# Layer 1 feed-forward cycles: half of the coupling moves from VectorE to ScalarE, and TensorE gets small identity matmuls

**Profiler page.** One profiled execution on the slowest core, in us unless ns is written; L12 is line 12 of the kernel. 1 busy time (PEld: TensorE's weight loads), 2 busy tenths in 40 slices (PEclk: granted clock), 3 DMA queues, 4 the chain that ended last, 5 costly groups with the idle time before them and its releaser, 6 DMA issues.

```text
span 375.0 us, 5747 instructions
## 1 busy us (share of the span) xinstructions
PE 345.5 (92%) x2019; PEld 245.0 (65%) x2019; DVE 291.2 (78%) x637; ACT 230.7 (62%) x323; POOL 66.6 (18%) x108
## 2 busy tenths in 40 slices
PE   0899999999998786997979999999999999999996
PEld 0576868778783221594437777777777778885655
DVE  3759787677754499775699999899989998639763
ACT  1354434334307655656597888888888888655461
POOL 3470010010001000047022300403242214001000
PEclk9999999999999999999998999999999999999999
DMA  6500000000000000000000000000000000000101
GB/s 186 146 3 2 0 3 1 2 0 2 0 2 0 1 0 0 2 1 2 0 0 2 1 0 2 0 0 0 0 0 0 0 0 2 0 3 0 30 28 56
DMA packets 10100, 4.43 MB, mean 12 GB/s; under 512 B 4056, under 2 KB 9952, under 8 KB 10080
## 3 DMA queue, kind: packets, MB, share of 16 engines
q1 hardware_dynamic: 9360, 4.10, 4.0%
q10 hardware_dynamic: 720, 0.07, 0.1%
HBM read 3.12 MB, written 1.05 MB: 11 GB/s over the span
## 4 chain that ended last, share of the span: by engine, by line
PE 78%; DVE 11%; ACT 7%; issue 2%; DMA 1%; POOL 0%; DVEq 0%
PE b L1505 15%; PE sc L1487 13%; PE b L1298 8%; PE turn L1496 7%; PE sc L1273 7%; PE sc L1546 3%; PE turn L1563 2%; PE b L1563 2%; DVE nrm L801 2%; PE turn L1285 2%; PE b L1285 2%; DVE band L983 1%; PE turn L1246 1%; PE b L1546 1%; DVE st L788 1%
## 5 line engine op out<-in xcount | busy, mean ns | idle before, releaser
L1505 PE MATMUL b<-v,pT 128*128 128x128 f32 x512 | 63.4, 278 | 0.0
L1505 PEld LDWEIGHTS b<-v,pT 128*128 128x128 f32 x512 | 60.8, 195 | 0.6 <-issue 0.5
L1046 DVE TENSOR_SCALAR band<-scores 128x2048 uint8<-128x2048 f32 (+1 forms) x51 | 57.0, 1172 | 1.3 <-ACT scores L650 1.3
L1487 PE MATMUL sc<-ybuf,qbuf 128*128 128x512 f32 x120 | 54.0, 592 | 0.0
L650 ACT ACTIVATE scores<-sc 128x1024 f32<-128x1024 f32 x32 | 32.6, 1024 | 18.9 <-PE sc L1487 15.9
L1496 PEld LDWEIGHTS turn<-ident,probs 128*128 128x128 f32 x256 | 30.0, 144 | 11.9 <-issue 7.4
L1298 PE MATMUL b<-v,pT 128*128 128x128 f32 x272 | 36.3, 280 | 1.0 <-DVE pT L897 0.9
L1496 PE MATMUL turn<-ident,probs 128*128 128x128 f32 x256 | 34.1, 277 | 3.2 <-ACT pT L704 1.6
L1487 PEld LDWEIGHTS sc<-ybuf,qbuf 128*128 128x128 f32 x120 | 21.8, 190 | 22.5 <-issue 22.5
L1098 DVE CUSTOM_DVE_ANT_0 probs<-mult,scores 128x2048 f32<-128x2048 uint8 x16 | 36.4, 2274 | 0.0
L704 ACT ACTIVATE pT<-turn 128x1024 f32<-128x1024 f32 x32 | 32.7, 1022 | 6.0 <-PE turn L1496 6.0
(11 more groups left out here) (268 smaller groups left out, 601.3 us busy)
## 6 DMA issues: line engine op xcount, KB each, us to landing
xres<-in_L_attn_x SPq DMA_DIRECT2D x4, 256.0 KB, 7.4
out<-xres SPq DMA_DIRECT2D x4, 256.0 KB, 2.3
wmod<-in_L_wmod SPq DMA_DIRECT2D x2, 192.0 KB, 5.3
wmod<-in_L_wmod SPq DMA_DIRECT2D x1, 384.0 KB, 7.5
wfc_raw<-in_L_ffn_w_fc SPq DMA_DIRECT2D x4, 64.0 KB
wpr_raw<-in_L_ffn_w_proj SPq DMA_DIRECT2D x1, 256.0 KB
wqkv<-in_L_attn_W_qkv SPq DMA_DIRECT2D x1, 192.0 KB, 4.4
wqkv_raw<-in_L_attn_Wq SPq DMA_DIRECT2D x1, 64.0 KB, 3.3
```

Source lines behind the costliest of these rows:

```text
L1046: last = nc.vector.tensor_scalar(steps8[:, k, a:b], scores[:, u, a:b], BAND_EDGES[k] / SCALE1, float(BAND_FLIPS[k]), ALU.is_ge, ALU.mult)
L1487: last = mm(bank[c], qbuf[:, u, :], kT[:, c * C:(c + 1) * C], start=True, stop=True)
L1505: last = mm(bank[6 + u][:, 0:P], pT[:, k // TPC, k % TPC, :], v[:, k, :], start=(k == 0), stop=(k == T - 1))
```

**Timings so far.**

| what | value |
|---|---|
| median of 3 executions | 380.05 us |
| the three | 380.05, 380.06, 376.93 us |
| the profiled execution, its own time | 376.94 us |
| span of the profiled execution | 375.0 us |
| whole span, busy: TensorE / VectorE / ScalarE | 92% / 78% / 62% |
| 129 to 138 us, busy: TensorE / VectorE / ScalarE | 7.04 / 8.19 / 4.66 us of 9 |
| granted TensorE clock in 120 to 160 us | 1.00 |
| granted TensorE clock in 180 to 200 and 200 to 205 us | 0.95 and 0.87 |
| TensorE idle for the new state (line 986) before its layer 1 | 0.93 us at 132.03, 0.93 us at 134.09, 0.94 us at 145.40, 0.93 us at 147.46 |
| VectorE's work in one cycle, 128x512 each | 4 couplings of 0.54 us, 4 gains and 4 new states of 0.69 us, 4 pairs of loss operations of 1.29 us |
| one 128x512 activation on ScalarE | 0.69 us |
| pitch of a 128-column identity product on TensorE (lines 1408 and 1409, 154.82 to 155.04) | 0.22 us |

**Reference program.**

```python
gf = global_net(x.mean(axis=1))          # once: layers 128-64-32-1, sigmoid
out = x
for _ in range(3):
    tf = sigmoid(gelu(gelu(gelu(out @ w1 + b1) @ w2 + b2) @ w3 + b3) @ w4 + b4)
    coupling = 0.1 + adaptive_range * (0.7 * gf + 0.3 * tf - 0.5) * 2.0
    out = out + coupling * twist(out)    # twist: quarters of the features swapped, some negated
```

**Patch.** ScalarE's tanh of half r = 0 is followed, chunk by chunk, by an Identity activation that makes the coupling (`couple_z0`). VectorE's `couple` of that half begins with the gain. Two semaphores are new: one tells ScalarE that the scalars are there, the other that the old coupling has been used. The loops of ScalarE and VectorE are written out. TensorE makes three 128x128 identity products into bank 6 ahead of layer 4 of half 0, and two into bank 0 behind it; nobody reads them.

```diff
@@ -617,24 +619,32 @@
             nc.scalar.activation(g_th[:, :], bank[CONTEXT_BANK][:, 0:1], ACT.Tanh, bias=gb3h[:, :], scale=0.5)\
               .then_inc(gc_ready, 1)
 
+            def couple_z0(cyc):
+                for u in range(2):
+                    act.wait_ge(z_psum[0], cyc * 2 + (u + 1))
+                    nc.scalar.activation(th[:, 0, u, :], bank[6 + u], ACT.Tanh, bias=cb4h[:, :], scale=0.5)\
+                      .then_inc(th_ready[0], 1)
+                    act.wait_ge(th_ready[0], 2 * cyc + (u + 1))
+                    if cyc >= 1:
+                        act.wait_ge(cpl_lost, cyc)
+                    nc.scalar.activation(cpl[:, 0, u, :], th[:, 0, u, :], ACT.Identity, bias=cpl_a[:, :],
+                                         scale=cpl_b[:, :]).then_inc(cpl_ready, 1)
+
             def cycle_act(cyc):
                 gelu3(1, cyc)
                 gelu2(0, cyc)
                 tanh_z(1, cyc)
                 gelu3(0, cyc)
-                tanh_z(0, cyc)
-
-            with act.Fori(0, CYCLES - 1) as cyc:
+                couple_z0(cyc)
+
+            act.wait_ge(scalars_ready, 1)
+            for cyc in range(CYCLES - 1):
                 cycle_act(cyc)
                 for r, u in ((1, 0), (1, 1), (0, 0)):
                     gelu1(r, u, cyc + 1)
                 gelu2(1, cyc + 1)
                 gelu1(0, 1, cyc + 1)
             cycle_act(CYCLES - 1)
-            for u in range(2):
-                act.wait_ge(th_ready[0], 2 * (CYCLES - 1) + (u + 1))
-                nc.scalar.activation(th[:, 0, u, :], th[:, 0, u, :], ACT.Identity, bias=cpl_a[:, :],
-                                     scale=cpl_b[:, :]).then_inc(cpl_ready, 1)
 
             def save_residual(g):
                 act.wait_ge(stats_ready, 2 * G + g + 1)
@@ -961,7 +971,8 @@
             dve.wait_ge(gc_ready, 3)
             link(nc.vector.tensor_scalar(cpl_a0[:, :], g_th[:, :], 0.7, None, ALU.mult))
             link(nc.vector.tensor_scalar(cpl_a1[:, :], cpl_a0[:, :], arange[:, :], None, ALU.mult))
-            link(nc.vector.tensor_scalar(cpl_a[:, :], cpl_a1[:, :], 0.1, None, ALU.add))
+            nc.vector.tensor_scalar(cpl_a[:, :], cpl_a1[:, :], 0.1, None, ALU.add).then_inc(scalars_ready, 1)
+            dve.wait_ge(scalars_ready, 1)
             base = links[0]
             dve.wait_ge(tw_ready, G)
 
@@ -973,16 +984,19 @@
                                         ALU.mult, ALU.add).then_inc(dve_chain, 1)
 
             def state(i, k):
-                return ybuf[:, bass.ds(i, 1), k * C:(k + 1) * C].rearrange("p a t -> p (a t)")
+                return ybuf[:, i, k * C:(k + 1) * C]
 
             def couple(r, cyc, at):
                 for u in range(2):
                     k = chunk_of(r, u)
-                    coupling(r, u, cyc)
-                    dve.wait_ge(dve_chain, at + (2 * u + 1))
+                    if r == 1:
+                        coupling(r, u, cyc)
+                        dve.wait_ge(dve_chain, at + (2 * u + 1))
+                    else:
+                        dve.wait_ge(cpl_ready, 2 * cyc + u + 1)
                     nc.vector.tensor_tensor(gain[:, r, u, :], cpl[:, r, u, :], vT[:, k * C:(k + 1) * C], ALU.mult)\
                       .then_inc(dve_chain, 1)
-                    dve.wait_ge(dve_chain, at + (2 * u + 2))
+                    dve.wait_ge(dve_chain, at + ((2 * u + 2) if r == 1 else (u + 1)))
                     nc.vector.tensor_tensor(state(cyc + 1, k), state(cyc, k), gain[:, r, u, :], ALU.add)\
                       .then_inc(y_ready[r], 1)
 
@@ -990,31 +1004,35 @@
                 for u in range(2):
                     ins = nc.vector.tensor_tensor(loss[:, r, u, :], cpl[:, r, u, :], state(cyc, chunk_of(r, u)),
                                                   ALU.mult)
-                ins.then_inc(dve_chain, 1)
-                dve.wait_ge(dve_chain, at)
+                if r == 0:
+                    ins.then_inc(cpl_lost, 1)
+                    dve.wait_ge(cpl_lost, cyc + 1)
+                else:
+                    ins.then_inc(dve_chain, 1)
+                    dve.wait_ge(dve_chain, at)
                 for u in range(2):
                     k = chunk_of(r, u)
                     vs = vT[:, k * C:(k + 1) * C]
                     ins = nc.vector.tensor_tensor(vs, vs, loss[:, r, u, :], ALU.subtract)
                 ins.then_inc(dve_chain, 1)
 
-            with dve.Fori(0, CYCLES - 1) as cyc:
-                couple(1, cyc, cyc * 12 + base)
-                couple(0, cyc, cyc * 12 + (base + 4))
-                lose(1, cyc, cyc * 12 + (base + 9))
-                lose(0, cyc, cyc * 12 + (base + 11))
-            links[0] = base + 12 * (CYCLES - 1)
+            for cyc in range(CYCLES - 1):
+                couple(1, cyc, cyc * 9 + base)
+                couple(0, cyc, cyc * 9 + (base + 4))
+                lose(1, cyc, cyc * 9 + (base + 7))
+                lose(0, cyc, cyc * 9 + (base + 9))
+            links[0] = base + 9 * (CYCLES - 1)
 
 
             def last_gain(g):
                 r, u = 1 - g // 2, g % 2
-                if g < 2:
+                if r == 1:
                     coupling(r, u, CYCLES - 1)
                     links[0] += 1
                     dve.wait_ge(dve_chain, links[0])
                 else:
-                    dve.wait_ge(cpl_ready, g - 1)
-                nc.vector.tensor_tensor(gain[:, r, u, :], (cpl if g < 2 else th)[:, r, u, :],
+                    dve.wait_ge(cpl_ready, 2 * (CYCLES - 1) + u + 1)
+                nc.vector.tensor_tensor(gain[:, r, u, :], cpl[:, r, u, :],
                                         vT[:, g * C:(g + 1) * C], ALU.mult).then_inc(gain_ready, 1)
 
 
@@ -1389,12 +1407,18 @@
             context_layer(2)
             pe.wait_ge(wvp_ready, 1)
 
+            def stay_warm(b, n):
+                for _ in range(n):
+                    mm(bank[b][:, 0:P], ident[:, :], ident[:, :], start=True, stop=True)
+
             with pe.Fori(0, CYCLES - 1) as cyc:
                 layer3(1, cyc)
                 layer2(0, cyc)
                 layer4(1, cyc)
                 layer3(0, cyc)
+                stay_warm(6, 3)
                 layer4(0, cyc)
+                stay_warm(0, 2)
                 for r, u in ((1, 0), (1, 1), (0, 0)):
                     layer1(r, u, cyc + 1)
                 layer2(1, cyc + 1)
```

More of the change, by code:

```diff
@@ L269, in build @@
         cpl_ready = sem("cpl_ready")
+        cpl_lost = sem("cpl_lost")
+        scalars_ready = sem("scalars_ready")
         res_saved = sem("res_saved")
```

**After the run.** Faster: a run takes 0.69% less time than it did.

The changed kernel takes 375.86 us (median of 22 executions, 373.18 to 378.05) against 378.13 us (22 executions, 375.31 to 381.72). The ratio over all executions is 0.9931, interval 0.9907 to 0.9955: 0.7% faster. The two medians are 2.27 us apart, 0.6%. The three executions known before the result had a median of 380.05 us, the upper part of what 22 show.

What follows compares the result with a forecast made beforehand. VectorE was taken as close to the bound, with the equally long chain through the layers binding afterwards: 0.6 us per cycle, two cycles, 1.2 us off the upper 380 level, with some chance of the lower, gives 378.4; range 375.2 to 380.2 us.

Steps and rivals of the forecast that it cites:

- The coupling that moved: Layer 1's looped coupling cycles: two couplings (1.16 us) leave VectorE, one ahead of state (0,0), so 0.58 us per cycle gained.
- the longer chain: From state (0,0), ending about 133.9 us, TensorE and ScalarE go through the layers to the first half's tanh at about 140.86.
- The chain that binds afterwards: Coupling cycles after the change: the chain through the layers binds, shortened by 0.6 us per cycle, 1.2 us over two cycles.
- ScalarE in time: ScalarE's tanh from 129.91, a hop and a 0.69 us Identity: first coupling ready about 131.5, before VectorE wants it at 131.80.
- The fillers: Identity matmuls on TensorE: three take about 0.66 us inside a 0.91 us pause; two, 0.44 us, delay only a waiting product.
- The level of the time: Whole execution: before-times 376.93 and twice 380 read as a clock dip that comes or not, median at the upper.
- The way to the slower side: ScalarE's serial queue holds back gelu1, about 0.5 us per cycle with fillers, plus a further dip: 382 us; over 1% slower 0.07.

**Why the prediction was right about the direction and short on the size.**

The main cause: the three coupling cycles became 2.08 us shorter, and the gain has two parts of nearly the same size. Moving half 0's coupling to ScalarE gives 1.19 us: with the move kept and VectorE's loop put back, the way from the first to the third layer 4 of half 0 took 26.52 us against 27.71 us before. Fixed addresses for VectorE's state operations, a side effect of writing its loop out, give 0.9 to 1.0 us: with only the loop written out in the kernel before, the way took 26.74 us, 0.97 us less, and in the changed kernel they account for the 0.89 us from 26.52 to 25.63 us. The rest of the kernel passes the gain on: between executions with the same mean granted clock the change is 2.0 to 2.3 us faster (373.2 against 375.2 us at 1.00, 374.6 against 376.9 us at 0.995).

- **The coupling that moved.** The prediction had 0.58 us for each of two cycles, 1.2 us in all, since of two couplings only one stands ahead of the state of chunk (0,0), from which the longer chain starts. Right: 1.19 us measured.
- **The chain that binds afterwards.** It said that the chain through TensorE and ScalarE would bind, not VectorE. Right: VectorE idles 0.55 us for the tanh in the second cycle, where it had no idle time before. From the state of chunk (0,0) to that tanh it took 6.97 us in the kernel before, in the changed one and in every variant. Before, the two chains were as good as equal, as it said: the tanh ended at 140.91 (140.22 + 0.69; it had read 140.86), and the coupling started at 140.98 behind VectorE's own work.
- **ScalarE in time.** It put the first coupling at about 131.5 us; the trace has 131.47. The Identity took 0.81 us instead of the 0.69 it was given. In the first cycle that had no consequence; in the second it ended at 143.80, and the gain, due at 143.78 by the 0.61 us step of the first cycle, started at 143.84, which is 0.06 us lost. ScalarE's later gelus held nothing back.
- **The missed step.** It took the written-out loops for nothing and left them out of the sum. In the loop each new state of a chunk took its address from a register: 0.09 to 0.11 us of register work, sometimes 0.04 more, ran between the end of the wait for the gain and the start of the state, with 0.18 to 0.27 us of idle time in the timeline. With fixed addresses it starts 0.03 us after the gain. Three such states stand ahead of the chain's start in each cycle, 0.23 + 0.15 + 0.14 = 0.5 us by gain-to-state distances of 0.96, 0.88 and 0.87 us against 0.73. The sum was 1.2 us and should have been 2.1. The timeline before already showed it, as idle time of 0.27 and 0.18 us ahead of line 986, the state operation. The prediction's own working had the trace of it too: a cycle of 13.4 us with 12.9 us of work left half a microsecond without a cause. With VectorE's loop kept in the changed kernel but the states on fixed addresses the way took 25.60 us, so it is the address and not the loop.
- **The Trainium skill on this.** "Perfetto Trace Analysis", section "DVE / Act Engine Instruction", has an operation decoded and pushed into a wait queue, where its semaphores are awaited, so that decode is over when they come. The trace agrees for fixed addresses (0.03 us from gain to state); where register work stood between the wait and the operation, the state came 0.26 us behind.
- **The fillers.** It had the identity products inside a pause and worth nothing for the cycles. Right: without them the way took 25.64 us, and the clock was 1.00 from 124 to 172 us with and without.
- **The level of the time.** It read 376.93 and 380 us as a dip of the clock that comes or not. The dip is there: in the kernel before the clock stood at 0.50 (1.2 GHz) from 198 to 201 us, in the changed one from 195 to 201, after TensorE had been busy 1.65 of 4 us (193 to 197) and 2.58 of 4 us (190 to 194); in the changed kernel with VectorE's loop back, and in the kernel before with the loop written out, it stayed at 1.00 there. From the third layer 4 to the end of the span these two took 216.9 us, the kernel before 218.5 and the changed one 219.8. What failed is the choice of the level, made from three times: 22 executions put the median of before at 378.13 and not at 380.05. That is 1.9 of the 2.5 us by which 378.4 missed 375.86; the missed address work is 0.9 more, 0.45 the other way is what it had taken off for the chance of the lower level (380.05 - 1.2 - 0.45 = 378.4), and the last 0.2 is the difference between the medians' 2.27 and the 2.08 of the trace. Both misses have the same sign; that 375.86 us still lies within the stated 375.2 to 380.2 us is owed to the width of that range, not to the sum.
- **The Trainium skill on the dip.** "TensorE: Matmul & The Clock Gate", section "What's actually happening", says that a gate halves the clock by how busy the array has lately been. The trace agrees as far as it goes: the dip follows the pauses; but three variants with the same pauses (1.41 to 1.42 and 1.64 to 1.65 us of idle time) kept 1.00 there, so which execution dips is not told by the pauses.

The way to the slower side that it named, ScalarE's queue holding back the gelus, did not happen: ScalarE's first gelu of the next cycle came at 132.80 instead of 131.14, but the layer 2 that reads it started 0.99 us earlier than before (134.15 against 135.14). TensorE, in its fixed order, first had to make layer 1 of chunk (0,0), which waited for VectorE's state until 133.09.

**What to carry to other kernels.**

On a chain of short dependent operations, look at the idle time ahead of each one, even 0.2 us, and ask whether it has register work between its wait and its start; writing a loop of two turns out removed it here. Count everything that a diff changes: what looks like a mere rewriting of loops was nearly half of this gain. With changes of some 2 us in a time that moves in steps of 1.5 us, measure a distance inside the trace, between two instructions around the change, and compare whole times only between executions with the same mean granted clock. A variant with 0.89 us longer cycles had the lower median here (375.49 against 375.86 us), as none of its six executions had a mean clock below 0.995.

**What the runs showed of the hardware that was not expected.**

- A VectorE operation with its address from a register starts 0.26 us after the operation it waits for the first time in a turn of the loop and 0.18 us after it the other times, against 0.03 to 0.04 us with a fixed address. The pairs of loss operations read the state by the same register and show no gap: 0.61 us from the start of the last state to that of the first loss, in both kernels. No wait stands directly ahead of them in the program; that this is the reason was not tested.
- Register-valued waits cost nothing that shows: from the start of a coupling to that of its gain it is 0.58 us in both kernels, and the loop kept with fixed addresses has the cycle of the loop written out (25.60 against 25.63 us).
- A dip of TensorE's clock costs 1.6 us where it lasts from 198 to 201 us and 2.9 us where it lasts from 195 to 201 (218.5 and 219.8 us against 216.9 for the same work), and it can come in different places. In one execution it came between 20 and 40 us (0.91 there) and pushed all that follows by 1.65 us (130.42 against 128.77 us for the same instruction).
